# Edge attention of a graph layer on one core: three 32-column products move from VectorE to GpSimd, and the score transpose to mid body

## The diff under test

- GpSimd, not VectorE, makes the three products of 128 x 32 elements per group (`qk0`, the score in `hh[..., 1, C]`, and the second weight in `zw`). They stand between the second and the third gather of its body and after the fourth.
- The large product `hh` on VectorE, and the sums on TensorE with their copies on ScalarE, come one group later (`c - 9` for `c - 8`, `c - 10` for `c - 9`). The rings of `zs`, `zr` and `zw` have 4 buffers for 2.
- The transpose of three groups' scores goes to the bank `eat_ps` and stands in mid body, behind the first projection; ScalarE's copy of it stands behind that of the one-hot codes.
- 25 bodies are written out ahead of the loop.

```diff
 UNROLL = 12
-PEEL = 24
+PEEL = 25
 STORE_LAG = 12
...
     sb, sem = ph.sb, ph.sem
-    EA, QR, RR, PR, HR, OR, AG, ZR = 4, 6, 3, 6, 6, 6, 4, 3
+    EA, QR, RR, PR, HR, OR, AG, ZR, WR = 4, 6, 3, 6, 6, 6, 4, 3, 4
     ea = sb("e_ea", [P, EA, TILES, F])
...
     z = sb("e_z", [P, ZR, TILES, 3 * H, D])
-    zs = sb("e_zs", [P, 2, TILES, 3 * H])
+    zs = sb("e_zs", [P, WR, TILES, 3 * H])
     zln = sb("e_zln", [P, TILES, 2 * H])
-    zr = sb("e_zr", [P, 2, TILES, H])
-    zw = sb("e_zw", [P, 2, TILES, H, 2])
+    zr = sb("e_zr", [P, WR, TILES, H])
+    zw = sb("e_zw", [P, WR, TILES, H, 2])
     qk0 = sb("e_qk0", [P, TILES, H])
...
                         pe.wait_ge(s_oht, 1)
-                    if loop or x >= 6 + BATCH - 1:
-                        pe.wait_ge(s_qktc, batch(x - 6 - (BATCH - 1), i) + 1)
                     nc.tensor.matmul(misc, t["nfeat"][:], feat[:, kb, (x % BATCH) * GE:(x % BATCH + 1) * GE], start=True, stop=True).then_inc(s_ohtp, 1)
...
                         pe.wait_ge(s_eat, n)
+                    if loop or c >= 11 + BATCH - 1:
+                        pe.wait_ge(s_qktc, batch(c - 11 - (BATCH - 1), i) + 1)
                     for j in range(TILES):
...
                     last.then_inc(s_tr, 1)
-                sums(c - 9, i, loop, 0)
+                sums(c - 10, i, loop, 0)
                 x = c - 1
...
                     project(x, i, 0, y_ps, s_y)
+                x = c - 10
+                if is_batch_end(x, loop):
+                    n, ng = UNROLL * i + x, groups_in(x, loop)
+                    x0 = x - (ng - 1)
+                    pe.wait_ge(s_qk, n + 1)
+                    pe.wait_ge(s_eat, UNROLL * i + c + 1 if is_group(c, loop) else GROUPS)
+                    if loop or x >= BATCH:
+                        pe.wait_ge(s_qktc, batch(x, i))
+                    h0 = x0 % HR
+                    src = hh[:, h0:h0 + ng, :, :, 1, C].rearrange("p g t h -> p (g t h)")
+                    nc.tensor.transpose(eat_ps[0:H * TILES * ng, 0:P], src, ident[:]).then_inc(s_qkt, 1)
                 x = c - 5
...
                     pe.wait_ge(s_oht, n + 2 if loop or x < GROUPS - 1 else n + 1)
-                    if not loop and x == GROUPS - 1:
-                        pe.wait_ge(s_qktc, (x - 5 - (BATCH - 1)) // BATCH + 1)
                     for j in range(TILES):
...
                     last.then_inc(s_qx, 1)
-                sums(c - 9, i, loop, 1)
+                sums(c - 10, i, loop, 1)
                 x = c - 3
...
                     project(x, i, 2 * HC, u_ps, s_u)
-                x = c - 9
-                if is_batch_end(x, loop):
-                    n, ng = UNROLL * i + x, groups_in(x, loop)
-                    x0 = x - (ng - 1)
-                    pe.wait_ge(s_oh, n + 5 if loop or x + 5 <= GROUPS else GROUPS)
-                    if loop or x >= BATCH:
-                        pe.wait_ge(s_qktc, batch(x, i))
-                    h0 = x0 % HR
-                    src = hh[:, h0:h0 + ng, :, :, 1, C].rearrange("p g t h -> p (g t h)")
-                    nc.tensor.transpose(misc[0:H * TILES * ng, 0:P], src, ident[:]).then_inc(s_qkt, 1)
-            every(pe, body, GROUPS + 9)
+            every(pe, body, GROUPS + 10)
 
...
                     nc.scalar.activation(eat[:, c % 4, :], eat_ps, ACT.Copy).then_inc(s_eat, 1)
-                copy_sums(c - 9, i, loop, 0)
+                copy_sums(c - 10, i, loop, 0)
                 x = c - 5
...
                     nc.scalar.activation(oh[:, x % OR, :, :].rearrange("p j n -> p (j n)"), misc, ACT.Relu).then_inc(s_oh, 1)
+                x = c - 10
+                if is_batch_end(x, loop):
+                    b, kb, ng = batch(x, i), (x // BATCH) % 2, groups_in(x, loop)
+                    act.wait_ge(s_qkt, b + 1)
+                    if loop or x // BATCH >= 2:
+                        act.wait_ge(s_qst[kb], 16 * (2 * i + (x // BATCH) // 2))
+                    nc.scalar.activation(qkt[0:H * TILES * ng, kb, :], eat_ps[0:H * TILES * ng, 0:P], ACT.Copy).then_inc(s_qktc, 1)
                 x = c - 3
...
                         act.wait_ge(s_zw, n)
-                    nc.scalar.activation(zln[:], zs[:, x % 2, :, 0:2 * H], ACT.Ln, bias=t["eps_c"][:, 0:1], scale=1.0 / D).then_inc(s_zl, 1)
-                copy_sums(c - 9, i, loop, 1)
+                    nc.scalar.activation(zln[:], zs[:, x % WR, :, 0:2 * H], ACT.Ln, bias=t["eps_c"][:, 0:1], scale=1.0 / D).then_inc(s_zl, 1)
+                copy_sums(c - 10, i, loop, 1)
                 x = c - 7
...
                     act.wait_ge(s_zl, n + 1)
-                    if loop or x >= 2:
-                        act.wait_ge(s_qk0, n - 1)
-                        act.wait_ge(s_h, n - 1)
-                    nc.scalar.activation(zr[:, x % 2, :, :], zln[:, :, 0:2 * H:2], ACT.Exp, scale=-0.5).then_inc(s_zr, 1)
-                    nc.scalar.activation(zw[:, x % 2, :, :, 0], zln[:, :, 1:2 * H:2], ACT.Exp, scale=-0.5).then_inc(s_zw, 1)
-                x = c - 9
-                if is_batch_end(x, loop):
-                    b, kb, ng = batch(x, i), (x // BATCH) % 2, groups_in(x, loop)
-                    act.wait_ge(s_qkt, b + 1)
-                    if loop or x // BATCH >= 2:
-                        act.wait_ge(s_qst[kb], 16 * (2 * i + (x // BATCH) // 2))
-                    nc.scalar.activation(qkt[0:H * TILES * ng, kb, :], misc[0:H * TILES * ng, 0:P], ACT.Copy).then_inc(s_qktc, 1)
-            every(act, body, GROUPS + 9)
+                    if loop or x >= WR:
+                        act.wait_ge(s_qk0, n - WR + 1)
+                        act.wait_ge(s_h, n - WR + 1)
+                    nc.scalar.activation(zr[:, x % WR, :, :], zln[:, :, 0:2 * H:2], ACT.Exp, scale=-0.5).then_inc(s_zr, 1)
+                    nc.scalar.activation(zw[:, x % WR, :, :, 0], zln[:, :, 1:2 * H:2], ACT.Exp, scale=-0.5).then_inc(s_zw, 1)
+            every(act, body, GROUPS + 10)
 
...
 
-            def body(c, i, loop):
-                x = c - 3
+            def gathers(x, i, loop, first):
+
                 if is_group(x, loop):
                     n, k, kb = UNROLL * i + x, x % RR, (x // BATCH) % FB
-                    pool.wait_ge(s_ft[kb], 32 * (i + (x // BATCH) // FB + 1))
-                    if loop or x >= RR:
-                        pool.wait_ge(s_pt, n - RR + 1)
+                    if first == 0:
+                        pool.wait_ge(s_ft[kb], 32 * (i + (x // BATCH) // FB + 1))
+                        if loop or x >= RR:
+                            pool.wait_ge(s_pt, n - RR + 1)
                     pool.reg_add(last_node, nodes_less_2, 1)
-                    for j in range(TILES):
+                    for j in (first, first + 1):
                         at = (x % BATCH) * TILES + j
...
                                              bounds_check=last_node, oob_is_err=True).then_inc(s_ga[k], 16)
-            every(pool, body, GROUPS + 3)
+
+            def body(c, i, loop):
+                gathers(c - 3, i, loop, 0)
+                x = c - 8
+                if is_group(x, loop):
+                    n = UNROLL * i + x
+                    pool.wait_ge(s_zr, n + 1)
+                    if loop or x >= 1:
+                        pool.wait_ge(s_qk, n)
+                    g.tensor_tensor(out=qk0[:], in0=zs[:, x % WR, :, 2 * H:3 * H], in1=zr[:, x % WR, :, 0:H], op=ALU.mult).then_inc(s_qk0, 1)
+                x = c - 8
+                if is_group(x, loop):
+                    n = UNROLL * i + x
+                    pool.wait_ge(s_qk0, n + 1)
+                    if loop or x >= HR:
+                        pool.wait_ge(s_agg, 2 * (n - HR) + 2)
+                        pool.wait_ge(s_qkt, batch(x - HR, i) + 1)
+                    g.tensor_tensor(out=hh[:, x % HR, :, :, 1, C], in0=qk0[:], in1=z[:, x % ZR, :, 2 * H:3 * H, C], op=ALU.add).then_inc(s_qk, 1)
+                gathers(c - 3, i, loop, 2)
+                x = c - 8
+                if is_group(x, loop):
+                    n = UNROLL * i + x
+                    pool.wait_ge(s_qk, n + 1)
+                    pool.wait_ge(s_zw, n + 1)
+                    if loop or x >= WR:
+                        pool.wait_ge(s_h, n - WR + 1)
+                    g.tensor_tensor(out=zw[:, x % WR, :, :, 1], in0=hh[:, x % HR, :, :, 1, C], in1=zw[:, x % WR, :, :, 0], op=ALU.mult).then_inc(s_w2, 1)
+            every(pool, body, GROUPS + 8)
 
...
                                     in1=rows[:, x % RR, :, :].rearrange("p t (h c) -> p (t h) c", c=C), op=ALU.add).then_inc(s_pt, 1)
-                x = c - 8
-                if is_group(x, loop):
-                    n = UNROLL * i + x
-                    dve.wait_ge(s_zr, n + 1)
-                    if loop or x >= 1:
-                        dve.wait_ge(s_qk, n)
-                    v.tensor_tensor(out=qk0[:], in0=zs[:, x % 2, :, 2 * H:3 * H], in1=zr[:, x % 2, :, 0:H], op=ALU.mult).then_inc(s_qk0, 1)
                 x = c - 6
...
```

(30 more changed lines are left out.)

## What the kernel has to compute

```python
q = layer_norm(einsum('nf,hfd->hnd', x_node, Wq), gq, bq)      # k, v the same way
ke = layer_norm(einsum('ef,hfd->hed', x_edge, Wke), gke, bke)  # ve the same way
rel_k = layer_norm(concatenate([ke, k[:, src]], -1) @ relk_W + relk_b, relk_g, relk_beta)
qk = sum(q[:, dst] * rel_k, -1) / 4.0
lse = log(segment_sum(exp(qk - max), dst)) + max
rel_v = layer_norm(concatenate([ve, v[:, src]], -1) @ relv_W + relv_b, relv_g, relv_beta)
h = (qk - lse[dst]) * rel_v
agg = segment_sum(h, dst)
z = layer_norm(relu(agg @ z_W + z_b))
out = layernorm(x + z)
```

## The kernel as it stood

| | before |
|---|---|
| median of 3 executions | 3181.79 us (3177.86 to 3186.03) |
| profiled execution | 3180.77 us, span 3179.0 us |
| TensorE busy | 2873.8 us (90%) |
| VectorE busy | 3005.9 us (95%) |
| ScalarE busy | 2330.4 us (73%) |
| GpSimd busy | 2474.8 us (78%) |
| mean DMA rate | 227 GB/s |

### Profiler output for the unedited kernel

One profiled execution on the slowest core, in us unless ns is written; L12 is line 12 of the kernel. 1 busy time (PEld: TensorE's weight loads), 2 busy tenths in 40 slices (PEclk: granted clock), 3 DMA queues, 4 the chain that ended last, 5 costly groups with the idle time before them and its releaser, 6 DMA issues. The chain is left out here.

```text
span 3179.0 us, 74835 instructions
## 1 busy us (share of the span) xinstructions
PE 2873.8 (90%) x18674; PEld 2505.9 (79%) x18870; DVE 3005.9 (95%) x4143; ACT 2330.4 (73%) x5276; POOL 2474.8 (78%) x1853
## 2 busy tenths in 40 slices
PE   5659999999999999999999999999999999995935
PEld 3348888888888888888888888888888888883723
DVE  6869999999999999999999999999999999995837
ACT  2447787787887787887887887877887887873525
POOL 6678888888888888888888888888888888880883
PEclk8889999999999999999999999999999999997966
DMA  3567888888888888888888888888888888885532
GB/s 87 158 173 237 247 252 249 246 250 250 246 250 249 247 250 248 247 251 248 247 251 249 246 250 247 247 252 248 248 249 247 248 251 248 247 245 183 133 100 73
DMA packets 660920, 722.70 MB, mean 227 GB/s; under 512 B 97993, under 2 KB 554430, under 8 KB 660469
## 3 DMA queue, kind: packets, MB, share of 16 engines
q1 hardware_dynamic: 568201, 505.84, 49.6%
q0 software_dynamic: 84896, 211.67, 24.9%
q10 hardware_dynamic: 7756, 4.43, 0.6%
HBM read 482.87 MB, written 237.97 MB: 227 GB/s over the span
## 5 line engine op out<-in xcount | busy, mean ns | idle before, releaser
L1298 POOL DMA_INDIRECT e_rows<-node_table,e_gcol x1564 | 2180.5, 1394 | 478.8 <-issue 476.9
L1120 PE MATMUL banks<-w_edge,e_eat 128*128 128x240 f32 x6256 | 1398.3, 367 | 3.0 <-DVE e_p L1402 2.6
L1120 PEld LDWEIGHTS banks<-w_edge,e_eat 128*128 128x128 f32 x6256 | 1180.6, 190 | 113.3 <-DVE e_p L1402 10.9
L1113 PE MATMUL banks<-e_h,e_oh 128*128 128x256 f32 x3128 | 827.0, 387 | 8.1 <-ACT e_agg L1198 4.9
L1385 DVE TENSOR_REDUCE e_zs<-e_z 128x96 f32<-128x1440 f32 x391 | 646.2, 1653 | 0.2
L1113 PEld LDWEIGHTS banks<-e_h,e_oh 128*128 128x128 f32 x3128 | 534.1, 191 | 52.1 <-DVE e_h L1410 4.9
L1198 ACT ACTIVATE e_agg<-banks 128x512 f32<-128x512 f32 x782 | 465.1, 595 | 105.2 <-PE banks L1113 104.9
L1402 DVE TENSOR_TENSOR e_p<-banks,e_yr 128x960 f32<-128x960 f32 x391 | 448.7, 1148 | 3.3 <-PE banks L1120 3.3
L1410 DVE TENSOR_TENSOR e_h<-e_p,e_zw 128x960 f32<-128x960 f32 x391 | 448.8, 1148 | 0.1
L1350 DVE TENSOR_TENSOR e_p<-e_p,e_rows 128x960 f32<-128x960 f32 x391 | 448.8, 1148 | 0.0
L1420 DVE TENSOR_REDUCE e_yvar<-e_ysq 128x64 f32<-128x960 f32 x391 | 447.6, 1145 | 0.0
(11 more groups left out here) (412 smaller groups left out, 2559.5 us busy)
## 6 DMA issues: line engine op xcount, KB each, us to landing
tile_sums<-e_agg SPq DMA_DIRECT2D x391, 512.0 KB
e_q<-q_by_rank SPq DMA_DIRECT2D x1564, 96.0 KB
e_ea<-in_edge_attr SPq DMA_DIRECT2D x390, 256.0 KB
e_rows<-node_table,e_gcol POOLq DMA_INDIRECT x1564
edge_lse<-t_lse_sb SPq DMA_DIRECT2D x14, 448.0 KB, 3.6
edge_qk<-e_qkt SPq DMA_DIRECT2D x130, 48.0 KB
node_table<-n_tb SPq DMA_DIRECT2D x24, 240.0 KB, 2.4
n_x<-in_x SPq DMA_DIRECT2D x24, 128.0 KB, 2.2
```

Source lines behind the costliest of these rows:

```text
L1113: last = nc.tensor.matmul(agg_ps[:, (j % 2) * AW:(j % 2 + 1) * AW], oh[:, x % OR, j, :], hh[:, x % HR, j, :, :, :].rearrange("p h s d -> p ...
L1120: last = nc.tensor.matmul(out_ps[:, j // 2, (j % 2) * 2 * HC:(j % 2 + 1) * 2 * HC], eat[:, x % 4, j * P:(j + 1) * P], t["w_edge"][:, at:at ...
L1298: g.indirect_dma_start(out=rows[:, k, j, :], out_offset=None, in_=table, in_offset=bass.IndirectOffsetOnAxis(ap=gcol[:, kb, at:at + 1].bit ...
```

## Measured

New time over old: 1.0246, so slower.

| | before | after |
|---|---|---|
| median | 3182.97 us (3177.86 to 3186.03) | 3259.59 us (3256.73 to 3267.27) |
| ratio to before | | 1.0246, 95% interval 1.0235 to 1.0257 |
| span of the profiled execution | 3179.0 us | 3253.9 us |

The change made the kernel 2.5% slower. This is the page of the kernel after, its busy times and two of its costliest groups (line, engine, operation, count, busy time, mean ns, idle time before).

The account below looks back on a forecast made before the run. The prediction took TensorE to bound the kernel at 6.64 us per group: 0.17 us x 391 groups = 66 us gained, less 3 us for the added pipeline stage, about 3119 us. Predicted: 3122 us, range 3100 to 3230 us.

Parts of the forecast that it names:

- The bound without GpSimd: Per group, VectorE would need 6.42 us and TensorE 6.64 us, against 6.81 us before the change.
- the cap: TensorE's floor, taken to limit the kernel's time to no less than about 3110 us.
- TensorE's pause: At the score transpose after every third group, TensorE idles 0.67 us for ScalarE's copy; moved mid body, this should go.
- The price of the products on GpSimd: The three products add an estimated 0.6 to 0.75 us to GpSimd's work per group.
- The step that failed: On GpSimd, most of the three products fall into time that the long gathers now spend waiting.
- The strongest way to the other side: GpSimd limits at 7.4 us per group, VectorE waits for gathered rows, up to 3400 us; chance of slower 0.30.
- The added stage: The added stage of the pipeline takes 3 us off the gain.

## Review

### Why the prediction was wrong

The prediction was 3122 us, faster by 2%; the kernel takes 3259.59 us and is slower by 2.5%.

**The main cause.** Four gathers and three products per group, with the time for which VectorE's long operations hold them up, don't fit on GpSimd into the 6.60 us that the other engines need, in either of the two orders that ran. An operation of GpSimd that starts while VectorE's large product or its addition of gathered rows runs (1.15 us each, both inputs in SBUF) ends only after it, a gather by 0.88 us and a product by 0.13 us. Without any hold GpSimd needs about 6.4 us for its seven operations: in the run without VectorE's wait for the score product, a round of 8.13 us had 0.93 and 0.78 us of holds in it. Against 6.60 us that leaves some 0.2 us for holds. In the changed kernel they are 0.22 us in a gather (1.24 us for 1.02) and 0.66 us in the score product (0.93 us for 0.27), of which about 0.3 us are no loss, as the gap behind the score product is shorter by that (0.15 us for 0.46).

What VectorE sees of this is one wait per group, 0.26 us, for the score product (54.7 us in 213 waits). That product starts 0.41 us into the addition and is held up to its end, so the product into z starts 1.48 us behind the addition and not 1.07. With 5.54 us for the rest of VectorE's round that is 7.02 us per group, where it was 6.81: about 80 us in 391 groups.

It is shown by what was taken away: with the products left out the kernel took 3102.35 us; with the products kept and half of the gathers left out, 3100.92 us (one execution); with the products back on VectorE and all else as changed, 3191.39 us. With VectorE's wait for the score product taken away and all of GpSimd's operations kept, the kernel took 3555.14 us, 7.83 us per group, and VectorE waited for GpSimd's weights and rows instead. So the wait is where the loss shows, but not its whole cause; a gather took 1.35 us on average there for 1.09 in the changed kernel, which suggests that the wait also kept the two engines in the better of the two alignments; no run isolates that.

**The bound without GpSimd: right, with one small term missed.** The prediction took VectorE at 6.42 us and TensorE at 6.64 us per group. Without the products the group took 6.60 us, and TensorE was busy in 99.6% of the stretch. VectorE's own sum is 6.60 us too, not 6.42: the product into z and the sums that read it start 0.77 us apart with nothing between them, and they stood 0.77 us apart before too, with the small score product in between. So the three small operations had cost VectorE 0.22 us, not 0.4. VectorE's own sum and TensorE's share both put the floor at 6.60 us, and the miss changed nothing. The forecast of 3122 us would have been 20 us too high for that kernel, which also ran 8 us below the 3110 us that the prediction named as the cap.

**TensorE's pause: right.** The prediction took it to be off the path as long as VectorE is full. Moving the score transpose alone gave 3177.99 us, ratio 0.9991 (0.9980 to 1.0002): no change as long as VectorE is full.

**The price of the products on GpSimd: too low.** The prediction put 0.6 to 0.75 us, an estimate for which it named no row. They take 0.26, 0.27 and 0.30 us, together 0.83 us, and the second stands 0.23 us behind the first for its result. GpSimd's round without holds grew from 4 x 1.02 + 4 x 0.30 = 5.28 us to about 6.4 us, by 1.1.

**The step that failed: that the products fit into the time which the long gathers spend waiting.** Some of it was taken up: the blocked time fell from 6.81 - 5.28 = 1.53 to 0.88 us. But to run at 6.64 us with 5.28 + 0.6 to 0.75 us of its own work, GpSimd could stay blocked for only 0.61 to 0.76 us by the prediction's own figures, and with the 6.4 us that the runs show for only 0.2 us. The prediction had the numbers for the first remainder and did not ask for it. It named only VectorE's product as what holds gathers up; the second long gather of each group is held by the addition of gathered rows. It also took the waiting time as slack that may be used freely, and it isn't: a gather caught by the large product ends 0.88 us after that product, however early it came. With the last product left out GpSimd reached that point 0.19 us earlier, the gather took 1.44 us for 1.24, and the kernel took 3255.62 us, as if nothing had been saved.

**The strongest way to the other side was the right mechanism with too high a price**: 7.4 us per group was forecast for it, with all of the 1.5 us of blocking kept; it is 7.02, as 0.65 of them went away. The wait was another than the one named: VectorE stood 54.7 us in the stretch of 1,500 us for the score product, and for gathered rows 1.3 us in the whole run. The chance given to slower, 0.30, was too low for a kernel in which GpSimd showed no wait but issue gaps in the whole loop.

**The other order.** With all four gathers ahead of the products, the same operations took 3611.23 us: a gather then takes 1.21 us on average for 1.09, one round of GpSimd without holds is 6.88 us, and the score product is late by itself. The changed kernel's order was the better of the two that ran. Whether a third reaches 6.60 us stays open, as no run shows that every order meets the holds. Open is also how much has to be taken off GpSimd: all three products are enough, and so are two gathers (2.6 us), while the last product alone (0.18 us of the round) isn't.

**The added stage: too low.** The prediction put 3 us for it. With the products on VectorE and the added stage, the rings, the moved transpose and the 25 bodies kept, the kernel is 8 to 10 us slower than before (3191.39 us, ratio 1.0033). That is one variant, and its cause was not looked for.

### What to carry to other kernels

An engine without a wait in its list is not an engine with slack: add up what it does in a period when nothing holds it up, add what holds it up, and compare with the period that you hope for, not with the present one. Time that an engine spends blocked by another engine's long operations comes back only if the work falls elsewhere; a saving ahead of the block is lost in it. To find out who paces a loop, take the wait away by other data with all the work kept: if another wait for the same engine takes its place and the time doesn't fall, that wait alone was not the cause. Its neighbour can move too, so look at how long the blocked operations last in both runs.

### What the runs showed of the hardware

- A gather that starts on GpSimd while VectorE works on two inputs in SBUF (the large product or the addition, 1.15 us) ends about 0.88 us after it: 1.73 and 1.82 us in the kernel before, 1.24 us in the changed one, 1.44 and 1.95 us in two variants, against 1.02 us otherwise. These are the two operations of the kernel before that the gathers of 1519.20 and 1521.25 fall into:

```profile
1518.90 1.15 DVE L1410 TENSOR_TENSOR e_h<-e_p,e_zw 128x960 f32<-128x960 f32 x1
1521.03 1.15 DVE L1350 TENSOR_TENSOR e_p<-e_p,e_rows 128x960 f32<-128x960 f32 x1
```

- The product that reads its large operand from PSUM (L1406) and the reductions, up to 1.65 us long, held up none in the changed kernel: gathers that start in them took 1.02 and 1.04 us.
- A product of 32 columns on GpSimd takes 0.26 to 0.30 us; caught by VectorE's addition it took 0.93 us and ended 0.13 us behind it. The page "SBUF — State Buffer" of the Trainium skill, section "Who interferes with whom", says that a VectorE instruction with two SBUF inputs contends with GpSimd instructions that read SBUF; the trace agrees.
- The same page of the Trainium skill, section "Summary: rules for kernel authors", says that of two such instructions the second one to issue fully blocks until the first finishes. For a gather that comes first the trace differs: the gather of 1505.86 to 1506.90 in the changed kernel was in flight when the large product started at 1506.41, and neither was held up (1.04 us; the product started 1.06 us behind its forerunner, as everywhere). The gather that starts second is held up.
- Behind the score product the gap ahead of the next gather was 0.46 us where that product took 0.26 us, and 0.15 us where it was held up to 0.93 us.
- The other way round the cost is small: VectorE's addition took 1.21 us in place of 1.15 when a GpSimd product was under way at its start.
- VectorE's operations start 1.06 us apart at 960 elements though each lasts 1.15 us, but 0.77 us apart at 0.68 us where the reduction of 1440 elements reads what the product into z has just written. The addition and the product into z after it, which reads it too, stood 1.07 us apart, without such a gap; the runs don't show why.
